# A graph-layer kernel with a layer norm: who makes the shift of the norm, how many rows the bias products use, and who does the last graphs

## The chip, the cores and the metric

One Trainium2 chip, one core of it. The metric is the device time of one execution in microseconds (us). The time before is the median of three executions.

## The reference, cut to what matters

There are 64 graphs of 128 nodes with 128 features in float32. The adjacency matrices hold only 0 and 1 here, so that of the three directions of the layer only the loop direction (relation 1) acts:

```
h    = x @ W_loop.T
g    = h @ Wg_loop.T
vals = (h + b_loop) * sigmoid(g + bg_loop)
y    = x + relu(adj.T @ vals)              # per graph
out  = (y - mean(y)) / sqrt(var(y) + 1e-5) # over the 128 features
```

The kernel finds out on the chip whether an entry above 1 stands in the adjacency and has a second, general path for that, which the given inputs don't take.

## The kernel before

The 64 graphs are handled in 16 groups of four (`GB = 4`, `GROUPS = 16`). Every engine has a list of its own, written out by hand; semaphores order them. Nothing is scheduled by a planner.

Per group g:

- SyncE loads x into `rows` and the adjacency into `adj_sb`, twelve groups ahead (`AHEAD`); later loads are queued behind the stores of finished groups. `store(g)` writes `rows` back once all engines that normalise graphs of g are through.
- TensorE transposes the four x tiles (`transpose_x`), multiplies the transposed x by the joined weights for h and g. x and weights are split in a rounded part and a rest, so that there are three products a graph: `project_hi` makes two of them, `project_lo` one. `aggregate(g)` multiplies by the adjacency mask.
- ScalarE makes `xT_hi` (`copy_hi`), the sigmoid (`make_gate`), the mask (`make_mask`), and from group 2 on writes the biases into the accumulator ahead of the products (`fill_bias`). For groups 0 and 1 TensorE does that with `add_bias`: a matrix of ones times `bias_hl`, which holds the rounded bias in row 0 and its rest in row 32 (`LO_ROW`), with zeros between. One more such product spreads the bias over all partitions (`bias_spread`).
- VectorE makes `xT_lo` (`copy_lo`), the values (`make_vals`), y (`make_y`), and mean and variance (`measure`, `scale_var`).
- GpSimd raises variance + eps to the power -1/2 (`make_rstd`, by `ALU.pow`). VectorE then makes shift = -mean * rstd (`make_shift`). GpSimd and, for the last groups, ScalarE compute out = y * rstd + shift, one graph an instruction (`normalise`). VectorE takes some graphs of groups 14 and 15 itself and needs only mean and rstd for that.

Groups 0 to 9 have their variance, rstd and shift made in pairs ("units", 128x8 values), groups 10 to 15 one by one (128x4). The tables `NORM_POOL`, `NORM_ACT` and `NORM_DVE` say who normalises which graphs; groups 0 to 9 are GpSimd's.

GpSimd's list before is, from group 8 on: `normalise(8)`, `make_rstd(10)`, `normalise(9)`, `make_rstd(11)`, `normalise(10)` graphs 0 and 1, `make_rstd(12)`, `normalise(12)` graphs 0 and 1, `make_rstd(13)`, `make_rstd(14)`, `make_rstd(15)`. ScalarE's list ends with the normalisation of groups 10 and 11, the last half of the gate, `gate(15, 1)`, put between them, then groups 12 to 15, and the store of the first half of group 15.

TensorE's list opens with three products of ones (`keep_busy(3)`), the transposes of the two weights with one more product of ones behind them, the weight product, `transpose_x(0)`, `add_bias(0)`, the bias spread, `add_bias(1)`; then the loop over the groups: `project_hi(g)`, `project_lo(g)`, `transpose_x(g + 2)`, `aggregate(g - 1)`.

Of the kernel before, what the change touches and what calls it, by code (L numbers as in the profile page):

```python
# [7 lines left out]
F32 = mybir.dt.float32  # L8
F32R = mybir.dt.float32r
I32 = mybir.dt.int32  # L10
U32 = mybir.dt.uint32
ALU = mybir.AluOpType
# [10 lines left out]
GB = 4  # L23
# [7 lines left out]
STEEP = 1024.0  # L31

NORM_POOL = {10: (0, 1), 11: (), 12: (0, 1), 13: (), 14: (), 15: ()}
NORM_ACT = {10: (2, 3), 11: (0, 1, 2, 3), 12: (2, 3), 13: (0, 1, 2, 3), 14: (0, 1), 15: (0, 1)}
NORM_DVE = {14: (2, 3), 15: (2, 3)}


def gnn_resnorm_kernel(nc, x, adj, w_fwd, w_bwd, w_loop, wg_fwd, wg_bwd, wg_loop,
# [6 lines left out]
    with ctx:  # L45
        def sb(name, shape, dt):
            return ctx.enter_context(nc.sbuf_tensor(name, shape, dt))

        def sem(name):
            return ctx.enter_context(nc.semaphore(name))  # L50
# [7 lines left out]
        wcat_hi = sb("wcat_hi", [128, 2, D], F32R)  # L58
        wcat_lo = sb("wcat_lo", [128, 2, D], F32R)
        bias_row = sb("bias_row", [LO_ROW + 1, 2, D], F32)  # L60
        bias_hl = sb("bias_hl", [LO_ROW + 1, 1, 2 * D], F32R)
        bias_f = sb("bias_f", [128, 2, D], F32)
        warm = sb("warm", [128, 1], F32)

# [8 lines left out]
        stats = sb("stats", [128, GROUPS, GB, 3], F32)  # L73
        var_eps = sb("var_eps", [128, GROUPS, GB], F32)
        rstd = sb("rstd", [128, GROUPS, GB], F32)
        shift = sb("shift", [128, GROUPS, GB], F32)

        row_steep = sb("row_steep", [128, GROUPS], F32)
# [59 lines left out]
        y_ready = sem("y_ready")  # L138
        stats_ready = sem("stats_ready")
        var_ready = sem("var_ready")  # L140
        rstd_ready = sem("rstd_ready")
        shift_ready = sem("shift_ready")
        o_pool = sem("o_pool")
# [67 lines left out]
        def unit(g):  # L211


            return g // 2 + 1 if g < PAIRED else PAIRED // 2 + g - PAIRED + 1
# [72 lines left out]
        def _(pool):  # L287
            pool.memset(ones[:, :].bitcast(F32), 1.0).then_inc(ones_ready, 1)
            pool.memset(bias_row[:, :, :], 0.0).then_inc(bias_cleared, 1)
            pool.memset(ident[:, :], 0.0).then_inc(ident_cleared, 1)  # L290
            pool.memset(minus_half[:, :, :], -0.5).then_inc(half_ready, 1)
            pool.wait_ge(ident_cleared, 1)
# [4 lines left out]
            def make_rstd(g):  # L297
                pool.wait_ge(var_ready, unit(g))
                pool.tensor_tensor(of_unit(rstd, g), of_unit(var_eps, g),  # L299
                                   minus_half[:, 0:2 if g < PAIRED else 1, :], ALU.pow).then_inc(rstd_ready, 1)  # L300

            def normalise(g, graphs):
                pool.wait_ge(shift_ready, unit(g))
                for b in graphs:
                    ts = pool.tensor_scalar(rows[:, g, b, :], rows[:, g, b, :], rstd[:, g, b:b + 1],  # L305
                                            shift[:, g, b:b + 1], ALU.mult, ALU.add)
                if b == norm_pool(g)[-1]:
                    ts.then_inc(o_pool, 1)


            make_rstd(0)
            for g in range(0, PAIRED - 2, 2):
                normalise(g, range(GB))
                normalise(g + 1, (0, 1))
                make_rstd(g + 2)
                normalise(g + 1, (2, 3))
            normalise(8, range(GB))
            make_rstd(10)
            normalise(9, range(GB))
# [24 lines left out]
        def _(pe):  # L344
# [4 lines left out]
            def keep_busy(n):  # L349
                for _ in range(n):  # L350
                    ones_into(hg_ps[1][:, 0:2, :, :].rearrange("p b a d -> p (b a) d"))

            def add_bias(g):
                for b in range(0, GB, 2):
                    pe.matmul(hg_ps[g][:, b:b + 2, :, :].rearrange("p b a d -> p b (a d)"), ones[0:LO_ROW + 1, :],  # L355
                              bias_hl[:, :, :].broadcast_to([LO_ROW + 1, 2, 2 * D]), start=True, stop=True,
                              skip_group_check=True)

            def transpose_x(g):
# [20 lines left out]
            def aggregate(g):  # L380
# [3 lines left out]
                for i, graphs in enumerate(parts(g)):  # L384
                    pe.wait_ge(vals_ready, upto(g, i))
                    for b in graphs:
# [2 lines left out]
                    mm.then_inc(sums_done, 1)  # L389

            pe.wait_ge(ones_ready, 1)
            keep_busy(3)
            pe.wait_ge(ident_ready, 1)
            pe.wait_ge(wg_in, 16)
            pe.transpose(sum_ps[1][:, 0, :], wg_nat[:, 0, :], ident[:, :]).then_inc(wgT_done, 1)
# [7 lines left out]

            pe.wait_ge(bias_rounded, 2)
            add_bias(0)
            pe.matmul(sum_ps[1][:, 0:2, :].rearrange("p b d -> p (b d)"), ones[0:LO_ROW + 1, :], bias_hl[:, 0, :],
                      start=True, stop=True).then_inc(bias_spread, 1)
            add_bias(1)

            pe.wait_ge(wlo_ready, 2)  # L410

            for g in range(GROUPS):
                pe.wait_ge(hi_ready, g + 1)

                if g >= 2:
                    pe.wait_ge(bias_filled, g - 1)
                project_hi(g, 0)
                if g == 0:
                    transpose_x(1)
                pe.wait_ge(lo_ready, g + 1)  # L420
                project_lo(g, 0)
                if g + 2 < GROUPS:
                    transpose_x(g + 2)
                if g >= 1:
                    aggregate(g - 1)
# [43 lines left out]
        def _(act):  # L469
# [61 lines left out]
            make_mask(LAST)  # L531
            make_gate(LAST, 0)
            normalise(10, (2, 3))
            normalise(11, (0, 1))
            make_gate(LAST, 1)
            normalise(11, (2, 3))
            normalise(12, (2, 3))
            normalise(13, (0, 1, 2, 3))
            normalise(14, (0, 1))
            normalise(15, (0, 1))  # L540

            act.wait_ge(o_act, through(norm_act, LAST))
# [14 lines left out]
        def _(dve):  # L557
# [4 lines left out]
                .then_inc(wlo_ready, 1)  # L562

            dve.wait_ge(bias_in, 64)
            dve.tensor_copy(bias_hl[:, 0, :], bias_row[:, :, :].rearrange("p a d -> p (a d)")).then_inc(bias_rounded, 1)
            dve.wait_ge(bias_rounded, 1)
            dve.tensor_tensor(bias_hl[LO_ROW:, 0, :], bias_row[LO_ROW:, :, :].rearrange("p a d -> p (a d)"),
                              bias_hl[LO_ROW:, 0, :].bitcast(F32), ALU.subtract).then_inc(bias_rounded, 1)
            dve.wait_ge(whi_ready, 2)
            dve.tensor_tensor(wcat_lo[:, 1, :], xT_ps[1][:, 0:128], wcat_hi[:, 1, :].bitcast(F32), ALU.subtract)\  # L570
                .then_inc(wlo_ready, 1)
# [30 lines left out]
            def scale_var(g):  # L602
                dve.wait_ge(stats_ready, upto(g))
                dve.tensor_scalar(of_unit(var_eps, g), of_unit(stats[:, :, :, 2], g), 1.0 / D, EPS,  # L604
                                  ALU.mult, ALU.add).then_inc(var_ready, 1)

            def make_shift(g):
                dve.wait_ge(rstd_ready, unit(g))
                dve.scalar_tensor_tensor(out=of_unit(shift, g), in0=of_unit(stats[:, :, :, 1], g), scalar=-1.0,  # L609
                                         in1=of_unit(rstd, g), op0=ALU.mult, op1=ALU.mult)\  # L610
                    .then_inc(shift_ready, 1)

            def normalise(g):
                dve.wait_ge(rstd_ready, unit(g))
# [7 lines left out]
            for g in range(13):  # L622
                make_vals(g)
                if g >= 2:
                    measure(g - 2)
                if g >= 4 and g % 2 == 0:
                    make_shift(g - 3)
                copy_lo(g + 2)
                if g >= 1:
                    make_y(g - 1)  # L630
                if g >= 3 and g % 2 == 1:
                    scale_var(g - 2)
# [5 lines left out]
            scale_var(11)  # L638
            copy_lo(15)
            make_vals(14)  # L640
            make_shift(10)
            measure(12)
            make_shift(11)
            make_y(13)
            scale_var(12)
            make_vals(15, 0)
# [2 lines left out]
            measure(13)  # L649
            make_y(15, 0)  # L650
            scale_var(13)
            make_shift(12)
            measure(14)
            make_y(15, 1)
            scale_var(14)
            measure(15, 0)
            make_shift(13)
            measure(15, 1)
            scale_var(15)
            make_shift(14)  # L660
            normalise(14)
            make_shift(15)
            normalise(15)

            dve.wait_ge(mask_ready, GROUPS)
# [83 lines left out]
```

## Time and profile before

| | |
|---|---|
| median of three executions | 68.49 us (67.93 to 68.82) |
| the profiled execution, its own time | 68.24 us |
| its span | 66.1 us |
| around the span | 2.14 us |
| busy: TensorE, VectorE, ScalarE, GpSimd | 53.6, 46.1, 48.8, 34.4 us |

All times in the rows count from the start of the span. The names of lines are those of the kernel before: L299 is the power, L305 the normalisation on GpSimd, L514 that on ScalarE, L616 that on VectorE, L609 the shift, L604 the variance, L355 the bias products, L406 the spread of the bias, L365 the transposes, L371 `project_hi`, L376 `project_lo`, L387 `aggregate`, L346 the products of ones. Instructions of one engine overlap a little, so that the distance of two starts is what one of them costs its engine, and the duration is what someone who waits for it sees.

### The profile page before, as it was taken

The numbers are of one execution on the slowest core, as the hardware profiler recorded it, in microseconds if no ns is written. First come the engines' busy times: TensorE is split into PE (matmuls) and PEld (weight loads), VectorE is DVE, ScalarE is ACT, GpSimd is POOL, SyncE is SP. The second block draws the span as 40 slices with busy tenths as digits, with TensorE's granted clock in tenths as the row PEclk, the third lists the DMA queues.
The fourth block names the chain that finished last, engine by engine and source line by source line (L and its number), as shares of the span: only waits on it lengthen the run. The fifth ranks groups of instructions, "written<-read, shape, count | busy, mean of one in ns | idle before, by whom it ended". The sixth has DMA issues, their size and how long they took to land.

```text
span 66.1 us, 1296 instructions
## 1 busy us (share of the span) xinstructions
PE 53.6 (81%) x398; PEld 49.9 (76%) x398; DVE 46.1 (70%) x116; ACT 48.8 (74%) x100; POOL 34.4 (52%) x64
## 2 busy tenths in 40 slices
PE   4699999999999999999999999999999856100200
PEld 3286599999999999999999999999988745000000
DVE  0064200829699969997998998899799869966400
ACT  0824203999999999997999899979969957529600
POOL 5100000000000289579969978996999995597000
PEclk9999999999999999999999999999999999995555
DMA  0679999999999950393699899555035255541790
GB/s 0 180 206 300 300 300 292 290 291 289 291 295 291 290 124 4 102 267 112 165 288 298 249 275 312 174 159 159 5 105 144 78 159 149 169 127 32 202 274 0
DMA packets 25662, 12.79 MB, mean 194 GB/s; under 512 B 820, under 2 KB 25656, under 8 KB 25656
## 3 DMA queue, kind: packets, MB, share of 16 engines
q1 hardware_dynamic: 24712, 12.26, 69.7%
q10 hardware_dynamic: 944, 0.46, 2.4%
q8 instruction: 3, 0.05, 0.4%
q14 instruction: 3, 0.02, 0.1%
HBM read 8.52 MB, written 4.19 MB: 192 GB/s over the span
## 4 chain that ended last, share of the span: by engine, by line
PE 33%; POOL 25%; DVE 24%; issue 7%; DMA 4%
POOL rstd L299 17%; PE hg_ps L371 10%; POOL rows L305 8%; DVE xT_lo L577 7%; DVE rows L591 6%; PE xT_ps L365 6%; DVE stats L598 6%; PE sum_ps L387 5%; PE hg_ps L376 5%; DMA wg_nat<-in_L_gnn_Wg_loop 4%; PE hg_ps L355 3%; DVE vals L585 2%; DVE var_eps L604 1%; PE xT_ps L400 1%; DVE rows L616 1%
## 5 line engine op out<-in xcount | busy, mean ns | idle before, releaser
L299 POOL TENSOR_TENSOR rstd<-var_eps,minus_half 128x4 f32<-128x4 f32 (+1 forms) x11 | 14.2, 1298 | 23.9 <-DVE var_eps L604 23.7
L305 POOL TENSOR_SCALAR rows<-rows,rstd,shift 128x128 f32<-128x128 f32 x44 | 19.2, 452 | 1.7 <-DVE shift L609 1.7
L371 PE MATMUL hg_ps<-wcat_hi,xT_hi 128*128 128x256 f32 x64 | 18.1, 313 | 0.0
L387 PE MATMUL sum_ps<-vals,mask 128*128 128x128 f32 x124 | 16.7, 277 | 1.4 <-DVE vals L585 1.3
L371 PE MATMUL hg_ps<-wcat_lo,xT_hi 128*128 128x256 f32 x64 | 16.6, 289 | 0.0
L387 PEld LDWEIGHTS sum_ps<-vals,mask 128*128 128x128 f32 x124 | 15.1, 192 | 1.9 <-issue 1.9
L490 ACT ACTIVATE hg_ps<-bias_f 128x1024 f32<-128x1024 f32 x14 | 14.5, 1036 | 1.7 <-DVE vals L585 1.5
L577 DVE TENSOR_TENSOR xT_lo<-xT_ps,xT_hi 128x512 fp32r<-128x512 f32 x16 | 10.9, 682 | 5.2 <-ACT xT_hi L485 5.2
L371 PEld LDWEIGHTS hg_ps<-wcat_hi,xT_hi 128*128 128x128 f32 x64 | 12.6, 197 | 0.7 <-issue 0.7
L585 DVE TENSOR_TENSOR vals<-hg_ps,gate 128x512 f32<-128x512 f32 (+1 forms) x17 | 11.1, 653 | 2.3 <-ACT gate L499 2.1
L371 PEld LDWEIGHTS hg_ps<-wcat_lo,xT_hi 128*128 128x128 f32 x64 | 12.7, 198 | 0.0
L485 ACT ACTIVATE xT_hi<-xT_ps 128x512 fp32r<-128x512 f32 x16 | 9.6, 597 | 3.9 <-PE xT_ps L365 3.9
L598 DVE BATCH_NORM_STATS2 stats<-rows 128x6 f32<-128x256 f32 x32 | 12.3, 422 | 0.0
L376 PE MATMUL hg_ps<-wcat_hi,xT_lo 128*128 128x256 f32 x64 | 11.0, 293 | 0.1
L365 PE MATMUL xT_ps<-ident,rows 128*128 128x128 f32 x64 | 10.6, 292 | 0.0
L591 DVE SCALAR_TENSOR_TENSOR rows<-sum_ps,rows 128x512 f32<-128x512 f32 (+1 forms) x16 | 10.6, 662 | 0.0
L499 ACT ACTIVATE gate<-hg_ps 128x512 f32<-128x512 f32 (+1 forms) x17 | 9.6, 564 | 0.8 <-PE hg_ps L376 0.7
L507 ACT ACTIVATE mask<-adj_sb 128x512 f32<-128x512 uint32 x16 | 10.2, 637 | 0.0
L376 PEld LDWEIGHTS hg_ps<-wcat_hi,xT_lo 128*128 128x128 f32 x64 | 9.2, 198 | 0.3 <-DVE xT_lo L577 0.3
L514 ACT ACTIVATE rows<-rows,shift,rstd 128x128 f32<-128x128 f32 x16 | 6.7, 482 | 3.1 <-DVE shift L609 3.1
L365 PEld LDWEIGHTS xT_ps<-ident,rows 128*128 128x128 f32 x64 | 8.3, 152 | 0.0
L609 DVE SCALAR_TENSOR_TENSOR shift<-stats,rstd 128x4 f32<-128x4 f32 (+1 forms) x11 | 1.9, 171 | 4.3 <-POOL rstd L299 4.3
(42 smaller groups left out, 24.6 us busy)
## 6 DMA issues: line engine op xcount, KB each, us to landing
adj_sb<-in_adj SPq DMA_DIRECT2D x16, 256.0 KB, 5.4
rows<-in_x SPq DMA_DIRECT2D x15, 256.0 KB, 5.5
out<-rows SPq DMA_DIRECT2D x15, 256.0 KB, 2.4
rows<-in_x ACTq DMA_DIRECT2D x1, 256.0 KB, 3.0
out<-rows SPq DMA_DIRECT2D x1, 128.0 KB, 2.5
out<-rows ACTq DMA_DIRECT2D x1, 128.0 KB, 2.6
w_nat<-in_L_gnn_W_loop SPq DMA_DIRECT2D x1, 64.0 KB, 2.1
wg_nat<-in_L_gnn_Wg_loop ACTq DMA_DIRECT2D x1, 64.0 KB, 2.3
```

Source lines behind the costliest of these rows:

```text
L299: pool.tensor_tensor(of_unit(rstd, g), of_unit(var_eps, g), minus_half[:, 0:2 if g < PAIRED else 1, :], ALU.pow).then_inc(rstd_ready, 1)
L305: ts = pool.tensor_scalar(rows[:, g, b, :], rows[:, g, b, :], rstd[:, g, b:b + 1], shift[:, g, b:b + 1], ALU.mult, ALU.add)
L365: t = pe.transpose(xT_ps[g % 2][:, b * N:(b + 1) * N], rows[:, g, b, :], ident[:, :])
L371: pe.matmul(hg_ps[g % 2][:, b, :, :], xT_hi[:, g % 2, b * N:(b + 1) * N], w[:, :, :], start=False, stop=True, skip_group_check=True)
L376: mm = pe.matmul(hg_ps[g % 2][:, b, :, :], xT_lo[:, g % 2, b * N:(b + 1) * N], wcat_hi[:, :, :], start=False, stop=True, skip_group_check= ...
L387: mm = pe.matmul(sums_of(g, graphs)[:, b - graphs[0], :], mask[:, g % MASKS, b, :], vals[:, g % VALS, b, :], start=True, stop=True)
L490: act.activation(hg_ps[g % 2][:, :, :, :].rearrange("p b a d -> p b (a d)"), bias_f[:, :, :].rearrange("p a d -> p (a d)").unsqueeze(1) .b ...
L507: act.activation(mask[:, g % MASKS, :, :], adj_sb[:, g, :, :].bitcast(U32), ACT.Relu, bias=1.0 - STEEP, scale=STEEP, accum_out=row_steep[: ...
L577: dve.tensor_tensor(xT_lo[:, g % 2, :], xT_ps[g % 2][:, :], xT_hi[:, g % 2, :].bitcast(F32), ALU.subtract).then_inc(lo_ready, 1)
L585: dve.tensor_tensor(vals[:, g % VALS, graphs, :], hg_ps[g % 2][:, graphs, 0, :], gate[:, g % 2, graphs, :], ALU.mult).then_inc(vals_ready, 1)
L591: dve.scalar_tensor_tensor(out=rows[:, g, span(graphs), :], in0=sums_of(g, graphs), scalar=0.0, in1=rows[:, g, span(graphs), :], op0=ALU.m ...
L598: st = dve.bn_stats(stats[:, g, b:b + 2, :].rearrange("p b s -> p (b s)"), rows[:, g, b:b + 2, :].rearrange("p b d -> p d b"))
```

## The change

- GpSimd makes the shift. VectorE writes -mean into a new tile `neg_mean` right behind the variance (in `scale_var`), and GpSimd multiplies it by rstd in `make_rstd`, behind its own power. GpSimd's multiplication waits for its own power, and its normalisations wait for its own multiplication. VectorE's eleven `make_shift` calls go.
- GpSimd's order for groups 0 to 7 becomes: power and shift of a pair, then all eight graphs of the pair. Before, the power of the next pair stood ahead of the pair's last two graphs.
- `bias_hl` gets 128 rows, cleared by one more memset on GpSimd, and the bias products use all 128 rows of ones and of `bias_hl`.
- `keep_busy(3)` becomes `keep_busy(4)`, and `add_bias(1)` moves from ahead of `project_hi(0)` to behind `project_lo(0)`.
- Graph 1 of group 14 goes from ScalarE to VectorE; ScalarE normalises one graph instead of two of group 11 ahead of `gate(15, 1)`, and three behind it.

```diff
-NORM_ACT = {10: (2, 3), 11: (0, 1, 2, 3), 12: (2, 3), 13: (0, 1, 2, 3), 14: (0, 1), 15: (0, 1)}
-NORM_DVE = {14: (2, 3), 15: (2, 3)}
+NORM_ACT = {10: (2, 3), 11: (0, 1, 2, 3), 12: (2, 3), 13: (0, 1, 2, 3), 14: (0,), 15: (0, 1)}
+NORM_DVE = {14: (1, 2, 3), 15: (2, 3)}
...
-        bias_hl = sb("bias_hl", [LO_ROW + 1, 1, 2 * D], F32R)
+        bias_hl = sb("bias_hl", [128, 1, 2 * D], F32R)
...
             pool.memset(bias_row[:, :, :], 0.0).then_inc(bias_cleared, 1)
+            pool.memset(bias_hl[:, :, :].bitcast(F32), 0.0).then_inc(bias_cleared, 1)
...
                                    minus_half[:, 0:2 if g < PAIRED else 1, :], ALU.pow).then_inc(rstd_ready, 1)
+                pool.wait_ge(neg_ready, unit(g))
+                pool.wait_ge(rstd_ready, unit(g))
+                pool.tensor_tensor(of_unit(shift, g), of_unit(neg_mean, g), of_unit(rstd, g), ALU.mult)\
+                    .then_inc(shift_ready, 1)
...
-            make_rstd(0)
             for g in range(0, PAIRED - 2, 2):
+                make_rstd(g)
                 normalise(g, range(GB))
-                normalise(g + 1, (0, 1))
-                make_rstd(g + 2)
-                normalise(g + 1, (2, 3))
+                normalise(g + 1, range(GB))
+            make_rstd(8)
             normalise(8, range(GB))
...
-                    pe.matmul(hg_ps[g][:, b:b + 2, :, :].rearrange("p b a d -> p b (a d)"), ones[0:LO_ROW + 1, :],
-                              bias_hl[:, :, :].broadcast_to([LO_ROW + 1, 2, 2 * D]), start=True, stop=True,
+                    pe.matmul(hg_ps[g][:, b:b + 2, :, :].rearrange("p b a d -> p b (a d)"), ones[:, :],
+                              bias_hl[:, :, :].broadcast_to([128, 2, 2 * D]), start=True, stop=True,
...
-            keep_busy(3)
+            keep_busy(4)
...
-            pe.matmul(sum_ps[1][:, 0:2, :].rearrange("p b d -> p (b d)"), ones[0:LO_ROW + 1, :], bias_hl[:, 0, :],
+            pe.matmul(sum_ps[1][:, 0:2, :].rearrange("p b d -> p (b d)"), ones[:, :], bias_hl[:, 0, :],
                       start=True, stop=True).then_inc(bias_spread, 1)
-            add_bias(1)
...
                 project_lo(g, 0)
+                if g == 0:
+                    add_bias(1)
...
-            normalise(11, (0, 1))
+            normalise(11, (0,))
             make_gate(LAST, 1)
-            normalise(11, (2, 3))
+            normalise(11, (1, 2, 3))
...
-            normalise(14, (0, 1))
+            normalise(14, (0,))
...
             dve.wait_ge(bias_in, 64)
+            dve.wait_ge(bias_cleared, 2)
...
                                   ALU.mult, ALU.add).then_inc(var_ready, 1)
-
-            def make_shift(g):
-                dve.wait_ge(rstd_ready, unit(g))
-                dve.scalar_tensor_tensor(out=of_unit(shift, g), in0=of_unit(stats[:, :, :, 1], g), scalar=-1.0,
-                                         in1=of_unit(rstd, g), op0=ALU.mult, op1=ALU.mult)\
-                    .then_inc(shift_ready, 1)
+                dve.tensor_scalar(of_unit(neg_mean, g), of_unit(stats[:, :, :, 1], g), -1.0, 0.0,
+                                  ALU.mult, ALU.add).then_inc(neg_ready, 1)
...
-                if g >= 4 and g % 2 == 0:
-                    make_shift(g - 3)
```

The eleven calls of `make_shift` on VectorE (the four in the loop, and those for groups 9 to 15) are taken out in the same way.

## Rows read from the trace of the kernel before

**Rows 1.** The page: span, busy shares, the chain that ended last by line

```profile
span 66.1 us, 1296 instructions
PE 53.6 (81%) x398; PEld 49.9 (76%) x398; DVE 46.1 (70%) x116; ACT 48.8 (74%) x100; POOL 34.4 (52%) x64
POOL rstd L299 17%; PE hg_ps L371 10%; POOL rows L305 8%; DVE xT_lo L577 7%; DVE rows L591 6%; PE xT_ps L365 6%; DVE stats L598 6%; PE sum_ps L387 5%; PE hg_ps L376 5%; DMA wg_nat<-in_L_gnn_Wg_loop 4%; PE hg_ps L355 3%; DVE vals L585 2%; DV
```

**Rows 2.** The chain in order of time, head (start, us, what)

```profile
5.68 1.15 PE hg_ps L355 x2
6.83 0.21 PE sum_ps L406
7.04 0.85 PE hg_ps L355 x2
7.90 2.00 PE hg_ps L371 x8
9.90 0.85 PE xT_ps L365 x4
10.75 0.85 PE hg_ps L376 x4
11.61 0.47 PE xT_ps L365 x4
12.08 0.95 PE hg_ps L371 x8
```

**Rows 3.** Timeline of TensorE: the head, then the groups (start, us, operation)

```profile
0.99 1.65 PE L346 MATMUL hg_ps<-ones 128*128 128x512 f32 x3 [0.99 <-POOL ones L288]
3.20 0.45 PE L395 MATMUL sum_ps<-ident,wg_nat 128*128 128x128 f32 x1 [0.57 <-DMA wg_nat<-in_L_gnn_Wg_loop]
...
22.86 0.37 PE L371 MATMUL hg_ps<-wcat_hi,xT_hi 128*128 128x256 f32 x1
...
47.63 0.36 PE L371 MATMUL hg_ps<-wcat_hi,xT_hi 128*128 128x256 f32 x1
```

**Rows 4.** Timeline of GpSimd: the head, first pair, last powers

```profile
1.12 0.20 POOL L290 MEMSET ident<- 128x128 f32 x1
1.27 0.10 POOL L291 MEMSET minus_half<- 128x8 f32 x1
1.56 0.29 POOL L293 TENSOR_SCALAR_AFFINE_SELECT ident<-ident 128x128 f32<-128x128 f32 x1 [0.20 <-POOL ident L290]
22.79 1.66 POOL L299 TENSOR_TENSOR rstd<-var_eps,minus_half 128x8 f32<-128x8 f32 x1 [20.94 <-DVE var_eps L604]
24.76 2.61 POOL L305 TENSOR_SCALAR rows<-rows,rstd,shift 128x128 f32<-128x128 f32 x6 [0.31 <-DVE shift L609]
28.49 1.65 POOL L299 TENSOR_TENSOR rstd<-var_eps,minus_half 128x8 f32<-128x8 f32 x1 [1.11 <-DVE var_eps L604]
...
56.89 0.89 POOL L305 TENSOR_SCALAR rows<-rows,rstd,shift 128x128 f32<-128x128 f32 x2 [1.40 <-DVE shift L609]
57.74 2.96 POOL L299 TENSOR_TENSOR rstd<-var_eps,minus_half 128x4 f32<-128x4 f32 x3
```

**Rows 5.** Timeline of VectorE: variance and shift

```profile
28.25 0.16 DVE L604 TENSOR_SCALAR var_eps<-stats 128x8 f32<-128x8 f32 x1
...
53.49 0.23 DVE L609 SCALAR_TENSOR_TENSOR shift<-stats,rstd 128x4 f32<-128x4 f32 x1 [0.94 <-POOL rstd L299]
...
58.78 0.16 DVE L609 SCALAR_TENSOR_TENSOR shift<-stats,rstd 128x4 f32<-128x4 f32 x1 [0.59 <-POOL rstd L299]
```

**Rows 6.** Timeline of ScalarE: its last normalisations and store

```profile
58.98 3.19 ACT L514 ACTIVATE rows<-rows,shift,rstd 128x128 f32<-128x128 f32 x8 [1.28 <-DVE shift L609]
62.20 0.40 ACTq L543 DMA_DIRECT2D out<-rows  x1
```

**Rows 7.** Groups by shape (busy us, mean ns of one, idle before)

```profile
L305 POOL TENSOR_SCALAR rows<-rows,rstd,shift 128x128 f32<-128x128 f32 x44 | 19.2, 452 | 1.7 <-DVE shift L609 1.7
L299 POOL TENSOR_TENSOR rstd<-var_eps,minus_half 128x8 f32<-128x8 f32 x5 | 8.2, 1646 | 23.7 <-DVE var_eps L604 23.7
L299 POOL TENSOR_TENSOR rstd<-var_eps,minus_half 128x4 f32<-128x4 f32 x6 | 6.0, 1008 | 0.1
L609 DVE SCALAR_TENSOR_TENSOR shift<-stats,rstd 128x8 f32<-128x8 f32 x5 | 0.8, 168 | 2.2 <-POOL rstd L299 2.2
```

More of the change, by code:

```diff
@@ L75, in gnn_resnorm_kernel @@
         rstd = sb("rstd", [128, GROUPS, GB], F32)
+        neg_mean = sb("neg_mean", [128, GROUPS, GB], F32)
         shift = sb("shift", [128, GROUPS, GB], F32)
@@ L140, in gnn_resnorm_kernel @@
         var_ready = sem("var_ready")
+        neg_ready = sem("neg_ready")
         rstd_ready = sem("rstd_ready")
@@ L564, in _ @@
             dve.wait_ge(bias_in, 64)
-            dve.tensor_copy(bias_hl[:, 0, :], bias_row[:, :, :].rearrange("p a d -> p (a d)")).then_inc(bias_rounded, 1)
+            dve.wait_ge(bias_cleared, 2)
+            dve.tensor_copy(bias_hl[0:LO_ROW + 1, 0, :], bias_row[:, :, :].rearrange("p a d -> p (a d)")).then_inc(bias_rounded, 1)
             dve.wait_ge(bias_rounded, 1)
-            dve.tensor_tensor(bias_hl[LO_ROW:, 0, :], bias_row[LO_ROW:, :, :].rearrange("p a d -> p (a d)"),
-                              bias_hl[LO_ROW:, 0, :].bitcast(F32), ALU.subtract).then_inc(bias_rounded, 1)
+            dve.tensor_tensor(bias_hl[LO_ROW:LO_ROW + 1, 0, :], bias_row[LO_ROW:, :, :].rearrange("p a d -> p (a d)"),
+                              bias_hl[LO_ROW:LO_ROW + 1, 0, :].bitcast(F32), ALU.subtract).then_inc(bias_rounded, 1)
             dve.wait_ge(whi_ready, 2)
@@ L640, in _ @@
             make_vals(14)
-            make_shift(10)
             measure(12)
-            make_shift(11)
             make_y(13)
@@ L651, in _ @@
             scale_var(13)
-            make_shift(12)
             measure(14)
@@ L656, in _ @@
             measure(15, 0)
-            make_shift(13)
             measure(15, 1)
             scale_var(15)
-            make_shift(14)
             normalise(14)
-            make_shift(15)
             normalise(15)
```

## The prediction

> **What bounds the kernel now.** I read the page's shares and its chain of waits first, then the timelines of the engines in three stretches. The shares name TensorE (81%), but the chain is led by GpSimd's power, with 17% of the span, though GpSimd is busy for only half of it [rows 1]. So the bound changes on the way, and each stretch has to be read alone.
>
> The head, up to 12 us, is TensorE at its lower level. Between 7.90 and 9.90 eight products of 256 columns take 2.00 us (with a first latency; one each 0.21 us), at 10.75 four take 0.85; at 12.08 eight take 0.95 us, 0.12 each [rows 2]. That is 1.2 GHz and then 2.4. The profile's own clock line shows full clock there all along; the steps of the products decide. The rise lies at about 11.3 us. What TensorE did before it: transposes and 33-row bias products until 7.9, then 3.4 us of products (and four transposes) that use all 128 rows [rows 2].
>
> The middle, 12 to 49 us, is TensorE too, now at its upper level. The first product of group 5 starts at 22.86, that of group 14 at 47.63 [rows 3]: 24.77 / 9 = 2.75 us a group, the same step as at the start of the stretch. VectorE's waits for rstd, 0.2 to 0.6 us a pair, did not slow TensorE there; they ate the slack ahead of `aggregate`. Taking them away gives nothing in this stretch.
>
> The tail is GpSimd. From 45.52 on it has no room, its shift of group 11 comes at 53.49 after a wait of 0.94 on VectorE, then its normalisation of group 12 waits 1.40 us for a shift that VectorE has in its list behind other work, and this puts the power of group 13 at 57.74 [rows 4, 5]. ScalarE waits for that shift until 58.98, does eight graphs in 3.19 us and issues the last store at 62.20 [rows 5, 6]. From that issue to the end of the span is 66.1 - 62.2 = 3.9 us, which the change doesn't touch. So the end of ScalarE's last normalisation, 62.17 us, is the mark to move.
>
> **The head, part by part.** The fourth product of ones costs 512 columns, 0.43 us (half of 0.85 for two [rows 2]). Three of them start at 0.99 and TensorE then stands idle 0.57 us until the weight arrives at 3.20 [rows 3]; cost 0, cover 0.57 against 0.43. The memset of 128x256 costs GpSimd 0.2 to 0.3 us and pushes `ident` from 1.85 to about 2.1 us; its readers start at 2.97 (ScalarE) and 3.2 (TensorE): 0. VectorE's added wait is for something done at 1.5 us, ahead of work at 4.47: 0. Rows 33 to 128 of a product cost no time, as the time goes by columns (0.85 us for two of 512 columns with 33 rows, 0.85 for four of 256 with 128 [rows 2]).
>
> `add_bias(1)` is 0.85 us at the lower level that moves behind `project_lo(0)`. `project_hi(0)` then starts at about 7.0 instead of 7.9; its `xT_hi` is ready at 6.3 and the rest of the weights at 5.5, x of group 1 lands well before 8.6. The same work is done in another order, so the move is worth 0 unless the clock rises before the moved piece runs (then 0.43).
>
> What can be worth something is the rise. Before, full-row products began in earnest at 7.90 [rows 2]. In the new list they begin at 5.68 with `add_bias(0)` and don't stop. If the rise moves with their start, it comes 2.2 us earlier, at about 9.1, and as the work takes half the time at the upper level, TensorE is 1.1 us ahead from then on. The bounds are 0 (the rise stays) and 1.7 (it comes at 7.9, so that nothing of what ran at the lower level from 7.9 to 11.3 does so still: 3.4 / 2). I take 1.1, which is nearer to what the rows show of the start of those products than either end. Everything behind is tied to TensorE or to variances that come from it, so the whole schedule shifts by that.
>
> A rule of the Trainium skill speaks against this: "TensorE: Matmul & The Clock Gate", Part 1, says that the clock follows how busy the engine has been; by it a product with 33 rows keeps the engine as busy as one with 128, and the head would gain nothing. The trace leans against it, because the engine was busy without a gap from 3.2 on and still at the lower level until 11.3, but the transposes in that stretch could explain that as well.
>
> **The middle and the tail: the price of a shift on GpSimd.** Call c what lies between the end of a power and the start of the next thing on GpSimd that needs or follows the shift: one wait for its own power, the multiplication, one wait for its own multiplication. The trace has none of the three.
>
> - The multiplication of 128x8: above the 0.10 us of a memset of that shape [rows 4]; below the 0.37 us that is left of the power when its four extra columns (1.646 - 1.008 = 0.64 us, 0.16 each) are taken off down to none [rows 7]. VectorE does it in 0.168 [rows 7], and GpSimd's select over 128 columns takes 0.29 [rows 4]. I take 0.2.
> - Each wait on itself: 0.07 to 0.10 us is what passes from VectorE's variance or shift to GpSimd's start (28.41 to 28.49 [rows 4, 5]); 0.24 is what passes from the end of the memset of `ident` at 1.32 to the select that waits for it at 1.56 [rows 4]. I take 0.10, since the first rows are of the same kind of operation.
>
> So c = 0.2 + 2 x 0.1 = 0.4 us, between 0.24 and 0.85. Without waits GpSimd's pair costs 1.64 + 8 x 0.435 = 5.12 us (0.435 is 2.61 / 6 [rows 4]), with c 5.52, against TensorE's 2 x 2.75 = 5.50. Before, GpSimd idled 0.55 us a pair, waiting for VectorE, so most of c goes into that. VectorE has its 0.2 to 0.6 us a pair back, so its variance is ready when GpSimd asks. The `neg_mean` costs VectorE 0.08 us a unit, less than the removed shift, and lies behind the variance, so that the power hides it.
>
> In time of the trace before, with the first power at 22.79 as before [rows 4], GpSimd then works without a break: 5 powers of 128x8 (8.2), 44 graphs (44 x 0.435 = 19.1), 6 powers of 128x4 (6.0), 11 c, and behind the last shift ScalarE's two graphs of group 15 (0.05 + 0.88). 22.79 + 8.2 + 19.1 + 6.0 + 0.93 + 11c = 57.05 + 11c. For c = 0.4 this is 61.45, against 62.17: 0.7 us gained. It is the last shift, of group 15, and no longer ScalarE's eight graphs in a row, that ends last: 4 x 0.4 + 0.4 us of groups 13 and 14 run while GpSimd does two more powers and shifts (2 x 1.4). The graph that moved from ScalarE to VectorE is therefore worth 0, and costs VectorE 0.3 us with cover: its five graphs end some 0.4 us before ScalarE's. `gate(15, 1)` waits for the shift of group 11, due at 53.2 here against 53.7 before, with one graph less ahead of it; `measure(13)` and the variance of 13 are then ready at 55.5, a microsecond before GpSimd asks at 56.4. The order of powers and graphs within a pair costs c once a pair in the open, which is counted.
>
> The sum: 68.24 - 1.1 - 0.7 = 66.4 us for the profiled execution. It lies 0.25 below the median of the three, so that 66.5 is what I write down, 2.9% below the median.
>
> **Rivals.**
>
> A. The rise doesn't move, as the rows of a product don't matter. For it: the rule above, and that the link to full rows rests on one rise in one execution. Then 68.3 - 0.7 = 67.6, no change by the bound of 2%. Chance 0.3.
>
> B. GpSimd becomes the bound and the change ends slower. Place: the eleven shifts in GpSimd's list, each between a power and what follows. Each 0.1 us of c above 0.4 costs 1.1 us at the end. The tail breaks even at c = 0.465; with the head's 1.1 the whole is level at 0.565, and it is 2% slower from 0.69 on (0.57 if the head gives nothing). At 0.75, two waits of 0.2 and a multiplication of 0.35, it is 57.05 + 8.25 = 65.3, 3.1 later, and 68.24 + 3.1 - 1.1 = 70.3 us. For it: the self-wait of 0.24 in the head [rows 4]. Against it: the short passes from VectorE to GpSimd. Chance 0.13.
>
> C. c is about 0.5, the head gains: 57.05 + 5.5 = 62.55, 0.4 later; 68.24 - 1.1 + 0.4 = 67.5. Chance 0.17. The Trainium skill, "GPSIMD Engine Reference", Engine selection, puts a two-input operation there at about twice VectorE's time; by that, and by it alone, the multiplication would be an estimated 0.34 us, c 0.54, and the result near this rival; no row of the trace before shows it.
>
> D. Both go well: the rise at 7.9 and c of 0.3. Then 57.05 + 3.3 = 60.35, and 68.24 - 1.7 - 1.8 = 64.7. Chance 0.15.
>
> **How the numbers follow.** The forecast has 0.25. Faster by over 2% (below 67.1, about what a measurement of this kernel can tell from no change) are the forecast, D, and the part of A in which c is 0.3 or less, 0.08: 0.48. Slower by over 2% (above 69.9) is most of B: 0.11. The rest, 0.41, is within. The range goes from D's 64.7 up to 69.6, which leaves out the upper part of B and what lies beyond D.
>
> **What would show it.** A step of 256-column products from 0.21 to 0.12 us at about 9.1 us; the first power at about 21.7; the distance from a power's end to the next normalisation near 0.4; GpSimd with almost no idle time behind the first power; no VectorE wait for rstd before group 14; ScalarE's last two graphs waiting for GpSimd's last shift. I am wrong if the rise stays at 11.3, if GpSimd's gap is 0.6 or more, or if TensorE's 2.75 us a group changes.

## The result and the profile after

The changed kernel takes 63.95 us (63.71 to 64.06, four executions) against 68.21 (67.67 to 68.82, four executions) before: ratio 0.9396, 95% interval 0.9317 to 0.9474, 6% faster. The forecast was 66.5 us with a range of 64.7 to 69.6, so it was wrong: the direction held, the size didn't, and the measured time lies below the range.

One thing has to be known to read the times. Over the whole study the kernel before was executed 46 times; 37 executions took 67.6 to 69.1 us and 9 took 64.9 to 65.6, with none between. The first four were all of the long kind. They are called the long and the short kind below; the experiments show what makes them.

The profiled execution took 63.71 us, its span 61.7. The page of the changed kernel, the same parts as [rows 1]:

```profile
span 61.7 us, 1322 instructions
PE 50.2 (81%) x399; PEld 47.6 (77%) x399; DVE 46.4 (75%) x117; ACT 48.5 (79%) x99; POOL 36.8 (60%) x76
```

The chain in order of time in its head (start, us, what), which answers to [rows 2]:

```profile
0.99 2.08 PE hg_ps L351 x4
...
4.81 0.53 PE xT_ps L370 x4
5.34 0.57 PE hg_ps L360 x2
5.91 0.12 PE sum_ps L411
...
6.12 1.18 PE hg_ps L376 x8
7.30 0.44 PE xT_ps L370 x4
7.74 0.47 PE hg_ps L381 x4
8.21 0.47 PE hg_ps L360 x2
8.68 0.43 PE xT_ps L370 x4
9.11 0.95 PE hg_ps L376 x8
```

Four transposes take 0.53 us at 4.81, where they took 0.85 before; the two bias products behind them run at the upper level already. The rise to 2.4 GHz lies at about 5.0 us, inside the transposes of group 0 and ahead of the first bias product. Before, it lay at 11.3 by the forecast's reading; the lines of [rows 2] put it nearer 11.6, as the four products at 10.75 still take 0.85 and the transposes behind them 0.47. `project_hi(1)` starts at 9.11 instead of 12.08.

GpSimd's timeline, which answers to [rows 4]:

```profile
19.74 1.66 POOL L302 TENSOR_TENSOR rstd<-var_eps,minus_half 128x8 f32<-128x8 f32 x1 [17.64 <-DVE var_eps L611]
21.55 0.20 POOL L306 TENSOR_TENSOR shift<-neg_mean,rstd 128x8 f32<-128x8 f32 x1
21.85 3.47 POOL L312 TENSOR_SCALAR rows<-rows,rstd,shift 128x128 f32<-128x128 f32 x8
...
45.75 1.00 POOL L302 TENSOR_TENSOR rstd<-var_eps,minus_half 128x4 f32<-128x4 f32 x1
46.90 0.20 POOL L306 TENSOR_TENSOR shift<-neg_mean,rstd 128x4 f32<-128x4 f32 x1
47.08 1.74 POOL L312 TENSOR_SCALAR rows<-rows,rstd,shift 128x128 f32<-128x128 f32 x4
```

From the power's end (21.40) to the first normalisation 0.45 us pass: 0.15 until the multiplication starts, 0.20 for it, 0.10 until the next start. In this single group it is 0.33 (46.75 to 47.08), as the graphs behind it belong to a group whose shift is already there; over the six single groups it is 0.29 to 0.44. Behind 19.74 GpSimd waits for no other engine any more. The end of ScalarE's list, beside [rows 6]:

```profile
54.63 2.03 ACT L520 ACTIVATE rows<-rows,shift,rstd 128x128 f32<-128x128 f32 x5 [1.42 <-POOL shift L306]
57.52 0.88 ACT L520 ACTIVATE rows<-rows,shift,rstd 128x128 f32<-128x128 f32 x2 [0.86 <-POOL shift L306]
58.43 0.40 ACTq L549 DMA_DIRECT2D out<-rows  x1
```

ScalarE waits for GpSimd's last shift before its last two graphs, as forecast; that this wait doesn't end the kernel is shown with the experiments on head and tail. Where the time went, on the forecast's own two marks (the first power and the end of ScalarE's list) in both profiled executions:

| | before | changed | gained |
|---|---|---|---|
| start of the span to GpSimd's first power | 22.79 | 19.74 | 3.05 |
| first power to the issue of the last store | 39.41 | 38.69 | 0.72 |
| issue of the last store to the end of the span | 3.90 | 3.27 | 0.63 |
| around the span | 2.14 | 2.01 | 0.13 |
| own time | 68.24 | 63.71 | 4.53 |

### The profile page after: what moved, and what is told of

Its sections match the earlier page's. It is cut to its first block, busy times and chain, and to the rows that moved or that the text cites. A ratio compares the mean times of both kernels' runs of the same rounds, so it can differ in the third digit from the quotient of the medians.

```text
span 61.7 us, 1322 instructions
## 1 busy us (share of the span) xinstructions
PE 50.2 (81%) x399; PEld 47.6 (77%) x399; DVE 46.4 (75%) x117; ACT 48.5 (79%) x99; POOL 36.8 (60%) x76
## 3 DMA queue, kind: packets, MB, share of 16 engines
HBM read 8.52 MB, written 4.19 MB: 206 GB/s over the span
## 4 chain that ended last, share of the span: by engine, by line
PE 43%; POOL 40%; DVE 5%; issue 5%; ACT 1%; POOLq 0%; DVEq 0%; ACTq 0%
POOL rows L312 20%; POOL rstd L302 18%; PE hg_ps L376 13%; PE sum_ps L392 9%; PE xT_ps L370 7%; PE hg_ps L381 6%; PE hg_ps L351 4%; POOL shift L306 3%; PE hg_ps L360 2%; DVE stats L605 1%; ACT gate L505 1%; DVE rows L619 1%; DVE xT_lo L584 1%; PE xT_ps L405 1%; DVE rows L598 1%
## 5 line engine op out<-in xcount | busy, mean ns | idle before, releaser
L312 POOL TENSOR_SCALAR rows<-rows,rstd,shift 128x128 f32<-128x128 f32 x44 | 19.1, 449 | 0.6
L376 PE MATMUL hg_ps<-wcat_hi,xT_hi 128*128 128x256 f32 x64 | 17.3, 303 | 0.1
L376 PE MATMUL hg_ps<-wcat_lo,xT_hi 128*128 128x256 f32 x64 | 15.9, 281 | 0.0
L376 PEld LDWEIGHTS hg_ps<-wcat_hi,xT_hi 128*128 128x128 f32 x64 | 12.1, 189 | 0.4 <-issue 0.4
L376 PEld LDWEIGHTS hg_ps<-wcat_lo,xT_hi 128*128 128x128 f32 x64 | 12.1, 189 | 0.0
L381 PE MATMUL hg_ps<-wcat_hi,xT_lo 128*128 128x256 f32 x64 | 10.4, 282 | 0.0
L370 PE MATMUL xT_ps<-ident,rows 128*128 128x128 f32 x64 | 9.7, 275 | 0.0
L370 PEld LDWEIGHTS xT_ps<-ident,rows 128*128 128x128 f32 x64 | 7.7, 143 | 0.1
```

Source lines behind the costliest of these rows:

```text
L370: t = pe.transpose(xT_ps[g % 2][:, b * N:(b + 1) * N], rows[:, g, b, :], ident[:, :])
L376: pe.matmul(hg_ps[g % 2][:, b, :, :], xT_hi[:, g % 2, b * N:(b + 1) * N], w[:, :, :], start=False, stop=True, skip_group_check=True)
L381: mm = pe.matmul(hg_ps[g % 2][:, b, :, :], xT_lo[:, g % 2, b * N:(b + 1) * N], wcat_hi[:, :, :], start=False, stop=True, skip_group_check= ...
```

## The experiments

Times are medians; "beside" names the kernel before in executions on the same chip, and its two kinds are given where they matter. The stretch from the start to the first power is called the head, that from the first power to the last store's issue the tail.

**One part of the head at a time.** `e1_four_ones` changes one line of the kernel before:

```diff
-            keep_busy(3)
+            keep_busy(4)
```

> The kernel before with one edit: four products of ones ahead of the weights instead of three. Theory 1 (the rise to 2.4 GHz at 4.9 us of the changed kernel comes from what TensorE does ahead of the weights, the fourth product of ones): rise at about 5 us, the same as in the changed kernel, project_hi of group 1 starts near 9.1 to 9.3 instead of 11.8, and the kernel is 2.5 to 3 us faster, ratio 0.96. Rival (the full rows or the new order are needed too): rise at 11.3 as before, ratio 1.00.

Measured: 68.90, 65.19, 68.92 and 68.59 us, beside 67.9 (one of seven at 65.1). The profiled execution has its rise still later, in `project_hi(1)`:

```profile
7.84 2.00 PE hg_ps L371 x8
...
11.55 0.85 PE xT_ps L365 x4
12.40 1.47 PE hg_ps L371 x8
```

Eight products in 1.47 us are half of them at the lower level: the rise is at about 13.4. The theory that the fourth product of ones brings it fell.

`e2_full_rows` widens the bias products of the kernel before and nothing else:

```diff
-                    pe.matmul(..., ones[0:LO_ROW + 1, :], bias_hl[:, :, :].broadcast_to([LO_ROW + 1, 2, 2 * D]), ...)
+                    pe.matmul(..., ones[:, :], bias_hl[:, :, :].broadcast_to([128, 2, 2 * D]), ...)
```

with the 128-row `bias_hl` and its memset.

> The kernel before with one edit: bias products over all 128 rows, with the memset for it; three products of ones, old order. Rival of the recorded prediction (the rise moves with the start of full-row products): rise at 8 to 9.1 us, 1.1 to 1.7 us faster, ratio 0.975 to 0.985. Theory 1 (the fourth product of ones alone matters): rise at 11.3, ratio 1.00.

Measured: 64.74, 64.64, 65.91 and 65.64 us; no execution of the long kind. The timeline of TensorE:

```profile
4.44 0.91 PE L366 MATMUL xT_ps<-ident,rows 128*128 128x128 f32 x4
5.11 0.71 PE L356 MATMUL hg_ps<-bias_hl,ones 128*128 128x512 f32 x2
```

The rise is at about 5.1 here, with three products of ones and the old order. The first power is at 19.67, the tail 39.40 as before. It is earlier and worth more than I had thought full rows could give. But it lies in the transposes, ahead of the first bias product, so that in this one execution the wide products can't have brought it; only the count of executions speaks for them here. Two of the four (65.64 and 65.91) lie 0.1 and 0.3 us above the top of the short kind.

`e3_three_ones` and `e4_33_rows` take one part out of the changed kernel each: `keep_busy(3)`, and 33 rows in the products (the memset and the wait stay).

> The changed kernel with three products of ones again, full rows and new order kept. Theory 1: the head's 3.0 us are lost, all but what the full rows give: between 1.1 and 3.0 us slower than the changed kernel, so 65 to 67 us. Rival (full rows or order bring the rise): 64 us as changed.

> The changed kernel with 33 rows again in the bias products, four products of ones kept. Theory 1: the rise at 4.9 lies ahead of the first bias product at 5.2, so it can't depend on its rows: 64 us as changed, unless the clock falls again behind 33-row products. Rival (full rows needed): slower by 1 us or more.

Measured: `e3` 64.52 us (64.35 to 65.33), the rise at about 7.7 in the profiled one (64.61). `e4` 66.33, 66.33, 66.44 and once 64.02. The chain of `e4`:

```profile
5.73 1.15 PE hg_ps L360 x2
6.88 0.21 PE sum_ps L411
7.10 2.00 PE hg_ps L376 x8
9.10 0.85 PE xT_ps L370 x4
9.95 0.61 PE hg_ps L381 x4
10.57 0.66 PE hg_ps L360 x2
11.22 0.59 PE xT_ps L370 x4
```

Here the rise lies at about 10.3. So the wide products, not the memset and not the added wait, keep the late rise away in most executions; yet one of four does without them.

The same lines show a second cost of 33 rows, besides the rise: each change between products of 33 and of 128 rows. The two products at 5.73 take 1.15 us, where two of 128 rows take 0.85 at the same level (5.67 in the lines of `e9` below), and the eight at 7.10 take 2.00 instead of 8 x 0.213 = 1.70. At the upper level it is 0.66 against 0.47 for the two products, and 0.59 against 0.44 for the transposes behind them (the changed kernel has 0.47 and 0.43 at 8.21 and 8.68). Two products of 33 rows behind others of 33 rows cost no more than wide ones: 0.85 at 7.04 in [rows 2]. The kernel before pays for one way in and one way out, 0.6 us at the lower level.

**Head and tail apart.** `e5_head_only` is the kernel before with the whole head of the change; `e7_shift_only` has only the shift on GpSimd with GpSimd's new order; `e6_shift_back` is the changed kernel with VectorE's shift and GpSimd's old list; `e8_share_back` undoes the sharing:

```diff
-NORM_ACT = {..., 14: (0,), 15: (0, 1)}
-NORM_DVE = {14: (1, 2, 3), 15: (2, 3)}
+NORM_ACT = {..., 14: (0, 1), 15: (0, 1)}
+NORM_DVE = {14: (2, 3), 15: (2, 3)}
...
-            normalise(11, (0,))
+            normalise(11, (0, 1))
             make_gate(LAST, 1)
-            normalise(11, (1, 2, 3))
+            normalise(11, (2, 3))
```

> The kernel before with the whole head of the change (four products of ones, full rows, add_bias(1) moved), shift and sharing of before. If head and tail add up as in the trace of the change (3.0 us head, 0.7 tail, 0.5 to 0.6 at the last stores): 3.0 us faster than before, about 65.3. Rival (the tail of before eats part of the head's gain, as GpSimd is late): 1.5 to 2.5 us faster.

> The changed kernel with the shift made by VectorE again and GpSimd's old order; head and sharing of the change kept. If the shift on GpSimd is worth 0.7 to 1.3 us: 64.7 to 65.3. Rival (shift on GpSimd is worth nothing, the new sharing is what gains): 64.0.

> The kernel before with the shift on GpSimd alone (neg_mean on VectorE, GpSimd's new order), old head and sharing. By the sum with c = 0.40 as measured in the changed kernel: last ScalarE normalisation at about 61.5 instead of 62.17, 0.7 us faster, up to 1.3 with the last stores apart. Rival (GpSimd becomes the bound, slower): 0.5 us slower or more.

> The changed kernel with the sharing of before: ScalarE takes two graphs of group 14 and two of group 11 ahead of the last gate. By the prediction, worth 0 (ScalarE waits for the last shift of GpSimd anyway): 64.0, within 0.2. Rival (the store of group 14 comes later and collides with the last stores, or the gate is late): 0.4 us slower.

Measured (median in us; the other columns are of the profiled execution):

| | median | head | tail | last store to end | first power to store of group 13 | that store to end |
|---|---|---|---|---|---|---|
| before | | 22.79 | 39.41 | 3.90 | 37.86 | 5.4 |
| `e5`: new head | 65.07 | 20.36 | 39.41 | 3.83 | 37.87 | 5.4 |
| `e6`: new head and sharing, old shift | 65.36 | 20.46 | 39.05 | 4.19 | 37.83 | 5.4 |
| `e8`: new head and shift, old sharing | 64.02 | 19.66 | 38.89 | 3.25 | 36.75 | 5.4 |
| `e7`: new shift alone | 66.72 | 22.60 | 38.83 | 3.27 | 36.69 | 5.4 |
| changed | | 19.74 | 38.69 | 3.27 | 36.56 | 5.4 |

`e5` is 68.24 - 65.43 = 2.8 us faster in the profiled pair, 2.43 of it in the head. The tail of 39.4 doesn't change when the head moves by 2.4 us.

The last store's issue, the mark of the forecast, is not what ends the kernel. `e6` issues it 0.36 us earlier behind the first power than `e5` and gains nothing, as it then takes 0.36 longer to the end. The mark that holds is the fourth store from the end, that of group 13, which goes out once ScalarE has done the four graphs of that group. From its issue to the end of the span 5.4 us pass in every profiled execution of the study (5.5 in `e12`), while the last store's distance varies from 3.27 to 4.2. SyncE's issue of it, before and changed:

```profile
60.65 0.37 SPq L245 DMA_DIRECT2D out<-rows  x1
...
56.30 0.37 SPq L247 DMA_DIRECT2D out<-rows  x1
```

The stages of the last microseconds show why. Before:

```profile
60.00:61.00 1.00, 0.00 (x0) 0.00 (x0) 0.70 (x4) 1.00 (x4) 0.70 (x1) 0.50 0.00 0
61.00:62.00 1.00, 0.37 (x1) 0.08 (x1) 0.53 (x4) 1.00 (x4) 0.00 (x0) 0.50 0.41 120
62.00:63.00 1.00, 0.00 (x0) 0.00 (x0) 0.37 (x2) 0.17 (x1) 0.00 (x0) 0.50 1.04 281
63.00:64.00 1.00, 0.00 (x0) 0.00 (x0) 0.00 (x0) 0.00 (x0) 0.00 (x0) 0.50 1.03 289
64.00:65.00 1.00, 0.00 (x0) 0.00 (x0) 0.00 (x0) 0.00 (x0) 0.00 (x0) 0.50 0.34 96
```

and in the changed kernel (the last number is GB/s, the one ahead of it the busy share of the DMA engines):

```profile
56.00:57.00 1.00, 0.00 (x0) 0.00 (x0) 0.44 (x2) 0.66 (x2) 1.00 (x1) 0.50 0.00 0
57.00:58.00 1.00, 0.18 (x1) 0.08 (x1) 0.68 (x3) 0.48 (x2) 0.34 (x2) 0.50 0.78 220
58.00:59.00 1.00, 0.19 (x1) 0.00 (x0) 0.42 (x2) 0.40 (x2) 0.00 (x0) 0.50 1.01 287
59.00:60.00 1.00, 0.00 (x0) 0.00 (x0) 0.00 (x0) 0.00 (x0) 0.00 (x0) 0.50 1.00 276
```

The DMA engines stand still until about 0.95 us behind the issue of group 13's store, then are full for 2.7 to 2.8 us (to 64.3 before, to 60.0 in the changed kernel), and the span ends 1.7 us later. The four stores are 768 KB together, which at the 280 to 290 GB/s of these stages is 2.7 us: the three later ones (61.42, 61.84 and 62.20 before; 56.77, 57.71 and 58.43 changed) are issued while the earlier ones still move and only have to come in time.

So the tail is worth 37.86 - 36.56 = 1.30 us, and nothing behind that mark. It comes from the shift of group 13: ScalarE begins this group's graphs at 58.98 before and at 54.63 in the changed kernel, 36.19 and 34.89 us behind the first power. The 0.72 and 0.63 of the table in the section on the result are these 1.3 us, cut at a mark in the middle. The shift gives nearly all of it (37.86 to 36.69 in `e7`); the sharing alone gives 0.19 (36.75 in `e8`, 36.56 with it), against 64.02 and 63.95 in the medians: nothing that can be measured.

**Order and the fourth product, on one chip.** Five rounds each. `e11_old_order` puts `add_bias(1)` back ahead of the loop, `e12_relief` is below.

> The changed kernel unaltered, as the measure for the three beside it on the same chip: 63.7 to 64.1 us in every execution. If the spread of the head's rise reaches it too (rises of 4.8 to 7.1 us were seen in three kernels with the same head): some executions at 64.3 to 64.5.

> The changed kernel with three products of ones. If the fourth product brings the rise forward more often: 0.3 to 0.7 us slower than the changed kernel beside it. Rival (the difference between 64.52 and 63.95 was chips and chance): within 0.2 of it.

> The changed kernel with add_bias(1) ahead of the loop again. If the rise comes near 5 us, both orders run the moved product at the upper level: within 0.2 us of the changed kernel. If the order matters (x of group 1 later, projections later): 0.4 us slower, the price of the product at the lower level in executions with a late rise.

Measured: `e9` (the changed kernel) 64.03 us (63.62 to 64.27), `e10` 64.13 (63.69 to 64.59), `e11` 63.98 (63.41 to 64.36). No difference. In the profiled `e9` the rise is at about 6.9, not 5.0, with the very same list:

```profile
4.81 0.85 PE xT_ps L370 x4
5.67 0.85 PE hg_ps L360 x2
6.52 0.21 PE sum_ps L411
6.73 1.05 PE hg_ps L376 x8
```

So the moment of the rise differs from one execution to the next. `e9` against those executions of the kernel before alone that are of the short kind has the ratio 0.9821 (0.9744 to 0.9897), 1.2 us: that is about the tail's share of the change, 1.3 us in the profiled pair. By the bound of 2% it can't be told from no change.

**What makes the two kinds.** Four more runs:

> The kernel before, unaltered. Of 31 executions so far 25 took 67.6 to 69.1 us and 6 took 64.9 to 65.6, none between. If the clock's rise makes the two: a profiled execution of 65 us shows the rise at 8 us or earlier and its first power at about 19.7 to 20.6, one of 68 to 69 us the rise at 10 to 13.5; the tail from the first power to the last store takes 39.4 us in both. Rival (something else in the tail makes the two): the tail differs.

`e13`: 67.83, 68.69, 65.35 and 68.91 us. The profiled one is of the long kind, head 22.34, tail 39.37, rise at about 10.7. A short execution of this kernel was not caught in a profile.

`e14_ones_in_full` leaves the bias products at 33 rows and adds other work over all rows ahead of them:

```diff
             transpose_x(0)
+            keep_busy(3)
 
             pe.wait_ge(bias_rounded, 2)
```

> The kernel before with three more products of ones over all 128 rows between the transposes of group 0 and the first bias product, whose 33 rows stay. They cost 1.28 us at 1.2 GHz. If work over all rows in this stretch is what brings the rise forward, whoever does it: no execution near 68, most at 65.5 to 66.5 in spite of the added work. Rival (the bias products themselves have to be wide): 69 to 70 us in most executions.

Measured: 66.27, 66.18, 66.71 and 66.70 us, none long, 1.6 us faster than the median of the kernel before beside it (68.11) and 1.9% slower than its short executions (ratio 1.019, 1.0086 to 1.0295). The chain:

```profile
4.74 0.85 PE xT_ps L365 x4
5.59 0.75 PE hg_ps L346 x3
6.34 0.66 PE hg_ps L355 x2
```

The rise comes inside the added products, at about 5.7, and the 33-row products behind them run at the upper level. It isn't the bias products that have to be wide; useless work over all rows in the same place does it too, at its own price.

> The changed kernel with 64 of the 128 rows in the bias products. If it needs only more than 33 rows: 64.0 in all executions. If 64 rows are still too few in some: executions at 64 and at 66.3 side by side, as with 33 rows.

> The changed kernel with 33 rows, beside it on the same chip as 64 rows, to count executions: most at 66.3, some at 64.0. If the first look was chance and rows don't matter: all at 64.0.

`e15` (the changed kernel with 64 rows): 64.39, 66.52, 64.51, 64.31. One of four is late. `e16` (33 rows, beside it): 63.92, 66.63, 64.06, 64.22, 63.95, 64.26: here only one of six is late, where `e4` had three of four. Its profiled execution is a short one:

```profile
4.06 0.51 PE L405 MATMUL xT_ps<-wgT,w_nat 128*128 128x128 f32 x2
4.41 0.60 PE L370 MATMUL xT_ps<-ident,rows 128*128 128x128 f32 x4
5.17 0.72 PE L360 MATMUL hg_ps<-bias_hl,ones 33*128 33x512 f32 x2 [0.16 <-DVE bias_hl L574]
```

The rise lies ahead of the transposes, so that nothing behind it, the rows of the bias products included, had a part in it. `e4` and `e16` are the same kernel, one profiled in a late execution and one in an early: the first power is at 22.45 and 19.95, and the tail to the store of group 13 is 36.56 us in both. So in this pair the head alone makes the two kinds; for the kernel before the same is inferred from its times.

The rises of all profiled executions, by the steps of the products, fall in three places:

| rise | bias products over all rows | over 33 or 64 rows |
|---|---|---|
| ahead of the first bias product, up to 5.4 us | 3: the changed kernel, `e2`, `e8` | 2: `e16`, `e15` |
| 6.9 to 8.0 us, behind the bias products | 7: `e3`, `e5`, `e6`, `e9` to `e12` | none |
| 10 us or later | none | 5: before, `e1`, `e4`, `e7`, `e13` |

`e14`, with its rise at 5.7 in the added products, stands apart. Where the rise hasn't come ahead of the bias products, full rows go with one around 7.5 us, and 33 rows with one behind 10; the earliest rises need neither. Counting all executions by their times:

| | executions | late rise (long kind) |
|---|---|---|
| kernel before | 46 | 37 |
| `e1`: four ones, 33 rows, old order | 4 | 3 |
| `e7`: new shift, three ones, 33 rows, old order | 4 | 4 |
| `e4` and `e16`: changed kernel, 33 rows | 10 | 4 |
| `e15`: changed kernel, 64 rows | 4 | 1 |
| all rows in the bias products (the changed kernel, `e2`, `e3`, `e5`, `e6`, `e8` to `e12`) | 48 | 0, one in doubt |
| `e14`: 33 rows, added full products | 4 | 0 |

For the 33-row and 64-row kernels with the new order and the new tail, late means 66.3 to 66.6 us. Over all rows the same late rise would cost less, as the four changes of rows (0.95 us in `e4`) fall away: an estimated 65.4 us. The 65.33 of `e3` is the one in doubt. `e7` has the new tail, which is worth 1.2 to 1.3 us, so that its 66.4 to 67.4 us count as late (early ones would be near 64); its profiled execution had the rise at about 10.9.

**A better version.** `e12_relief` takes four graphs from GpSimd's list:

```diff
-NORM_POOL = {10: (0, 1), 11: (), 12: (0, 1), ...}
+NORM_POOL = {10: (), 11: (), 12: (), ...}
...
+            normalise(10, (0, 1, 2))
+            make_gate(LAST, 1)
+            normalise(10, (3,))
```

ScalarE does all of groups 10 to 13, VectorE all of group 14.

> The changed kernel with GpSimd relieved: it normalises no graph of groups 10 and 12 (ScalarE does), VectorE takes all four graphs of group 14, and the last half of the gate stands ahead of the last graph of group 10 in ScalarE's list. If GpSimd's list is what bounds the tail of the changed kernel (four graphs at 0.435 us are 1.7 us, some of it held up by variances): 1.2 to 2.0 us faster than the changed kernel. Rival (ScalarE takes over as the bound, 19 graphs at 0.4 us): 0 to 0.5 us faster.

Measured: 63.22 us (62.71 to 63.25) against 64.03 beside it, 0.8 faster; less than expected. The head is 20.49. The last store is issued 1.29 us earlier behind the first power, but that of group 13 only 1.00 (35.56 against 36.56), and 5.5 us pass from there to the end. Its four last stores are issued at 56.05, 56.47, 57.18 and 57.89.

```profile
50.93 5.10 ACT L518 ACTIVATE rows<-rows,shift,rstd 128x128 f32<-128x128 f32 x13
56.99 0.88 ACT L518 ACTIVATE rows<-rows,shift,rstd 128x128 f32<-128x128 f32 x2 [0.96 <-POOL shift L306]
57.89 0.40 ACTq L546 DMA_DIRECT2D out<-rows  x1
```

ScalarE does thirteen graphs in a block without a wait, and the block ends at 56.03, when the store of group 13 goes out: ScalarE has taken over as the bound, as the rival in the expectation had it, though the gain is larger than that rival's 0 to 0.5 us. Its wait of 0.96 us for the last shift lies behind that mark and costs nothing.

## Why the prediction was wrong

- **The head, the rise: here it failed.** The term was 1.1 us and measured 3.05. I tied the rise to the start of the full-row products, 7.90 to 5.68, and so put it at 9.1. In the changed kernel it was at 5.0, ahead of the first bias product, and in `e9`, the same list, at 6.9. My upper bound of 1.7 us took 7.9 as the earliest rise, with no row behind it; work from 4.8 us on stood at the lower level and could be halved too. And I took one execution's rise for a property of the list. It is a draw each time, and what full rows change is the odds: 37 late of 46 before, none or one of 48 with them. The three times shown before, 67.9 to 68.8, are all of the long kind, so that the two kinds could not be seen in them.
- **The head, the rows: put at nothing.** "Rows 33 to 128 of a product cost no time" holds from one 33-row product to the next, but not where 33 and 128 rows meet. [rows 2] already had it, 1.15 against 0.85 us for the same two products and 2.00 against 1.70 for the eight behind them; I called it a first latency. An execution of the kernel before with a late rise loses these 0.6 us, and none with full rows does. Of the 2.97 us by which `project_hi(1)` starts earlier, about 0.6 are this and 2.4 the clock.
- **The rule against it.** "TensorE: Matmul & The Clock Gate", Part 1, of the Trainium skill says that the clock follows how busy the engine has been. By the busy time of the rows, 33-row products would have served as well; `e2` against the kernel before (0 of 4 late against 37 of 46) and `e14` speak against reading it so. The same part states that the moment varies from run to run, and with that the runs here agree: 5.0 and 6.9 us in two executions of one list. Why the number of rows matters stays open.
- **Rival A**, no move of the rise, fell. What is left of it is that a single early rise needs no full rows, as `e16` shows.
- **The order and the fourth product.** Costed at nothing, measured at nothing (`e10`, `e11`: within 0.1 us). Whether they shift the odds when there are 33 rows (37 of 46 late before and 3 of 4 in `e1` against 4 of 10 in `e4` and `e16`) is open; the counts are small, and `e4` and `e16` themselves differ.
- **The price of the shift.** Right. c was 0.45 for a pair and 0.29 to 0.44 for a single group, 0.41 on the mean; the multiplication 0.20. From the first power to the end of ScalarE's last graph the sum gave 61.45 - 22.79 = 38.66 us, the trace 58.40 - 19.74 = 38.66. The rivals B and C, a dearer c, fell. (Where B says 2% slower from 0.57 on if the head gives nothing, its own numbers give 0.59, and 66.44 with the 0.25 us added is 66.7, not 66.5; neither changes the outcome.)
- **The mark of the tail: the second step that failed.** I took the end of ScalarE's last graph for what ends the kernel and held the 3.9 us behind the last store fixed. They are 3.27, because the end hangs on the store of group 13 and 5.4 us behind it. The same prices put on that mark would have been right: from the first power to the shift of group 13 there are 8.2 us of pair powers, 19.1 of graphs, 4.0 of single powers and 9 x 0.4 of c, 34.9 us, and the trace has 34.89, where it was 36.19 before. That is 1.3 us, not 0.7.
- **The middle.** Right: TensorE kept its 2.75 us a group, and the tail of the kernels with the old shift and the old sharing is 39.3 to 39.4 us wherever the head ends.
- **The graph that moved** was worth 0 as said: 64.02 against 63.95 (`e8`).

Put together: 1.1 + 0.7 = 1.8 was forecast; 3.05 + 1.35 + 0.13 = 4.53 came. Had the rise in the profiled execution of before been an early one, the same change would be worth about 1.8% (`e9` against the short executions).

## What to carry to other kernels

When a kernel's start runs at the lower clock, take several executions before trusting one profile: two clusters of times with nothing between them are the mark of an event that comes early in some and late in others. Products that use few rows in the first microseconds could be widened with zeros here at no cost in time, which also took away the 0.3 us for each change of rows, and that was worth more than an engine's whole rebalancing. For the tail, cost a chain on a slow engine by start-to-start distances and a bounded price for each new wait. Then look for the store from which on the DMA engines stay full to the end: its issue, and not that of the last store, is the mark to move.

## What the runs showed of the hardware that was not expected

- Two 512-column products of 33 rows take as long as two of 128 rows (0.85 us at the lower level), but a change between the two costs TensorE 0.3 us at the lower level and 0.15 to 0.2 at the upper, on the way in and on the way out (`e4`, `e14`); 64 rows do the same at the upper level (two products in 0.66 us in `e15`).
- The clock's rise differs too: late (10.3 to 13.4 us in the profiled ones) in 37 of 46 executions with 33 rows, against none or one of 48 with 128. The added rows hold zeros in `bias_hl`; no run varied the values themselves.
- The last four stores, 768 KB, need 5.4 us from the first one's issue to the end of the span, in kernels whose last store is issued 3.27 to 4.2 us ahead of it.
- GpSimd waits for itself about as cheaply as for another engine: 0.15 us behind its power, 0.10 behind the multiplication, while its select in the head starts 0.24 behind the memset it waits for. A multiplication of 128x8 costs it 0.20 us, near VectorE's 0.168 for the same size [rows 7].
